# A state-space mixer with FFN: turning x and B to token partitions by a DRAM round trip and VectorE's block transposition in place of TensorE transposes

### What does this kernel compute?

```python
# x: (2, 512, 512); H = 64 heads of 64, state N = 128, 8 groups of 8 heads
def mixer(h):                                   # h = layernorm(x)
    proj = h @ in_proj_w.T                      # gate (4096) | x (4096) | B (1024) | C (1024) | dt (64)
    xBC  = silu(conv4(x | B | C) + conv_bias)   # depthwise causal convolution over tokens
    dt   = softplus(dt + dt_bias); dA = exp(-dt * exp(A_log))
    for t:                                      # per head, B and C shared by the 8 heads of a group
        state = state * dA[t] + dt[t] * x[t] (outer) B[t]
        y[t]  = state . C[t]
    y  = y + x * D
    yn = y * rsqrt(mean over group(y * y) + eps) * norm_weight * silu(gate)
    return yn @ out_proj_w.T
x = x + layernorm(mixer(layernorm(x)))
x = x + layernorm(down(silu(gate(h2)) * up(h2)))   # int4 weights with group scales, h2 = layernorm(x)
```

### What does the change do?

TensorE no longer transposes x and B. As soon as the convolution of an x or B tile of the next unit is done, SyncE stores the tile (128 channels by 512 tokens) to DRAM. For each chunk four DMAs, one for each 32 token rows of the destination, load it back with its 32x32 blocks in transposed order: of every block a row of 32 floats stays a row. VectorE's 32x32 transposition then turns the blocks, x from the landing tile into xdt (then multiplied in place by dt, whose table moves to the PSUM bank that the transposes used), and B into btok. Chunk 0 of a unit gets its x and its B by separate loads; the order of the tiles puts x first. B's blocks are transposed behind the matrix, and in the last step of a unit the matrix comes behind the projection's slot. wo is loaded in two halves of the size, and ScalarE splits the weights behind z_hi except in the step c = 1. Not shown: names, semaphores, the first unit's own order of loads and stores, and the buffers of the first wo.

```diff
-TILES = [(True, 0), (True, 1), (True, 2), (False, 0), (True, 3), (True, 4), (True, 5), (False, 1), (False, 2), (False, 3)]
+WE, CUM, DEC = range(3)
+
+
+
+TILES = [(True, 2), (True, 3), (True, 4), (False, 0), (True, 5), (True, 0), (True, 1), (False, 1), (False, 2), (False, 3)]
...
+BY_TOKEN = [0, 1, 2, 4, 5]
+NBT = len(BY_TOKEN)
+EARLY = CT
 SPLIT_AT = [1, 1, 2, 2, 3, 3, 5, 5, 6, 6]
-WO_AT = [2, 2, 6, 6]
+WO_AT = [1, 1, 5, 5]
...
+    xs_dram = nc.dram_tensor("xs_dram", [NU * NBT, P, L], F32, kind="Internal").ap()
+    xs_blocks = xs_dram.rearrange("(u k) (i b) (c j a) -> u c j b k i a", k=NBT, i=4, c=NC, j=4)
...
-        wo_raw = sb("wo_raw", [P, CT, DM], F32, mix)
+        wo_raw = sb("wo_raw", [P, 2, DM], F32, mix)
...
+        land = sb("land", [P, NBT, Q], F32, mix)
...
-        B_OP, B_XT, B_S, B_YD, B_YO = bank[3:8]
+        B_OP, B_DT, B_S, B_YD, B_YO = bank[3:8]
+        dt_tab = B_DT.rearrange("p (u c h) -> p u c h", u=NU, c=NC)
...
+            def store_x(u, b, k):
+
+                n = BY_TOKEN[k]
+                sp.wait_ge(xc_done, u * NTILE + n + 1)
+                sp.dma_start(xs_dram[u * NBT + k], xc[:, b, TILES[n][1], :]).then_inc(s_xs[k], 16)
+
+            def load_x_blocks(u, c, q, part):
+
+                ks = range(NBT) if c > 0 else range(EARLY) if part == 0 else range(EARLY, NBT)
+                for k in ks:
+                    sp.wait_ge(s_xs[k], (u + 1) * 16)
+                wait(sp, bt_done, q)
+                for j in range(4):
+                    sp.dma_start(land[j * 32:(j + 1) * 32, ks[0]:ks[-1] + 1, :].rearrange("p k i -> p (k i)").rearrange(
+                        "p (k i a) -> p k i a", i=4, a=32), xs_blocks[u, c, j, :, ks[0]:ks[-1] + 1]).then_inc(s_land[part], 16)
...
             def body(g):
                 for b, c, u, q, more, gn, bn in steps(g):
+                    if more and c == 1:
+                        store_x(u + 1, bn, 0)
+                    if more and c == 2:
+                        store_x(u + 1, bn, 1)
+                        store_x(u + 1, bn, 2)
                     if c < NC - 2:
                         load_cum(g, b, c + 2, u, q + 2)
                         load_ecum(g, b, c + 2, u)
+                        load_x_blocks(u, c + 2, q + 2, 0)
                     elif more:
                         load_cum(gn, bn, c + 2 - NC, u + 1, q + 2)
-                        load_ecum(gn, bn, c + 2 - NC, u + 1)
+                        if c == 2:
+                            store_x(u + 1, bn, 3)
+                            load_x_blocks(u + 1, 0, q + 2, 0)
+                            store_x(u + 1, bn, EARLY)
+                        else:
+                            load_x_blocks(u + 1, 0, q + 1, 1)
+                            load_ecum(gn, bn, c + 2 - NC, u + 1)
+                            load_x_blocks(u + 1, 1, q + 2, 0)
                     st = b * NC + c
                     if not last_group(g):
                         for n in range(NTILE):
                             if SPLIT_AT[n] == st + 1:
                                 load_w(g + 1, n)
-                        if st == 0:
-                            load_wo(g + 1)
+                        if st in (0, 3):
+                            load_wo(g + 1, (0, 1) if st == 0 else (2, 3))
...
-                pe.wait_ge(bt_done, min(q + 2, NU * NC))
+                pe.wait_ge(sm_done, min(q + 2, NU * NC))
...
-                wait(pe, bt_done, q)
                 wait(pe, ms_done, q - 1)
-                nc.tensor.matmul(B_S[:, 0:Q], xc[:, b, 0, s], xc[:, b, 1, s], start=True, stop=True)
-                nc.tensor.transpose(B_S[:, Q:2 * Q], xc[:, b, 0, s], ident).then_inc(st_done, 1)
-                wait(pe, xdt_done, q)
-                for k in range(CT):
-                    last = nc.tensor.transpose(B_XT[:, k * P:(k + 1) * P], xc[:, b, 2 + k, s], ident)
-                last.then_inc(xt_done, 1)
+                nc.tensor.matmul(B_S[:, 0:Q], xc[:, b, 0, s], xc[:, b, 1, s], start=True, stop=True).then_inc(st_done, 1)
...
-                    slot(SLOTS[c][0] if more else [], bn, u + 1)
-                    if not last_group(g):
-                        for n in range(NTILE):
-                            if SPLIT_AT[n] == b * NC + c:
-                                split_w(g + 1, n)
-                        for k in range(CT):
-                            if WO_AT[k] == b * NC + c:
-                                split_wo(g + 1, k)
+                    slot(SLOTS[c][0][:1] if more else [], bn, u + 1)
+                    if c == 1:
+                        splits(g, b * NC + c)
                     if last_group(g):
                         for t in tiles_in_part(3, [b * NC + c - 1]):
                             copy_x2(t)
                     act.wait_ge(z_done, q + 1)
                     wait(act, op_done, q)
                     nc.scalar.activation(z_hi[:], zbuf[:], ACT.Copy).then_inc(z_hi_done, 1)
+                    slot(SLOTS[c][0][1:] if more else [], bn, u + 1)
+                    if c != 1:
+                        splits(g, b * NC + c)
                     slot(SLOTS[c][1] if more else [], bn, u + 1)
...
+            def operands(b, c, u, q):
+
+                nd = u * (NC - 1) + c
+                dve.wait_ge(s_land[0], (q + 1) * 64)
+                wait(dve, yd_done, q)
+                wait(dve, xw_done, nd)
+                nc.vector.transpose(xdt[:].rearrange("p h d -> p (h d)"), land[:, 0:CT, :].rearrange("p k i -> p (k i)")
+                                    ).then_inc(xt_done, 1)
+                dve.wait_ge(xt_done, q + 1)
+                nc.vector.tensor_tensor(xdt[:], xdt[:], dt_tab[:, u, c, :].unsqueeze(2).broadcast_to([P, HG, HD]), ALU.mult
+                                        ).then_inc(xdt_done, 1)
+            def state_operand(b, c, u, q):
+
+                dve.wait_ge(s_land[1], (u + 1) * 64)
+                wait(dve, dh_done, u * (NC - 1) + c)
+                nc.vector.transpose(btok[:], land[:, CT, :]).then_inc(bt_done, 1)
+
             def matrix(b, c, u, q):
 
-                nd = u * (NC - 1) + c
                 dve.wait_ge(st_done, q + 1)
-                wait(dve, dh_done, nd)
                 wait(dve, yl_done, q)
                 nc.vector.tensor_tensor(smask, B_S[:, 0:Q], mask4, ALU.mult).then_inc(sm_done, 1)
-                nc.vector.tensor_copy(btok[:], B_S[:, Q:2 * Q]).then_inc(bt_done, 1)
-                dve.wait_ge(xt_done, q + 1)
-                wait(dve, yd_done, q)
-                wait(dve, xw_done, nd)
-                nc.vector.tensor_tensor(xdt[:], B_XT[:].rearrange("p (h d) -> p h d", h=HG),
-                                        tab[:, u, DT, c, :].unsqueeze(2).broadcast_to([P, HG, HD]), ALU.mult
-                                        ).then_inc(xdt_done, 1)
                 dve.wait_ge(e_done, q + 1)
                 dve.wait_ge(sm_done, q + 1)
                 nc.vector.tensor_tensor(cumb[:, c % 2, :, :], cumb[:, c % 2, :, :], smask.unsqueeze(1).broadcast_to([P, HG, Q]), ALU.mult
                                         ).then_inc(m_done, 1)
 
+            operands(0, 0, 0, 0)
+            slot([ALL_CONV + 1], 0, 0)
             matrix(0, 0, 0, 0)
-            slot(range(ALL_CONV + 1, NTILE), 0, 0)
+            state_operand(0, 0, 0, 0)
+            slot([ALL_CONV + 2], 0, 0)
...
-                    if nxt := following(b, c, u, more):
+                    nxt = following(b, c, u, more)
+                    if nxt:
+                        operands(*nxt, q + 1)
+                    if nxt and c < NC - 1:
                         matrix(*nxt, q + 1)
+                        state_operand(*nxt, q + 1)
                     if first:
                         dve.wait_ge(s_scr, 32)
                     slot(SLOTS[c][0] if more else [], bn, u + 1)
+                    if nxt and c == NC - 1:
+                        matrix(*nxt, q + 1)
+                        state_operand(*nxt, q + 1)
...
```

More of the change, by code:

```diff
@@ L33 @@
 NU = NB * NG
-DT, WE, CUM, DEC = range(4)
-TILES = [(True, 0), (True, 1), (True, 2), (False, 0), (True, 3), (True, 4), (True, 5), (False, 1), (False, 2), (False, 3)]
+WE, CUM, DEC = range(3)
+TILES = [(True, 2), (True, 3), (True, 4), (False, 0), (True, 5), (True, 0), (True, 1), (False, 1), (False, 2), (False, 3)]
 BANKS = [0, 1, 2, 0, 1, 2, 0, 1, 2, 1]
@@ L146, in mixer_and_ffn @@
         hdec = sb("hdec", [P, HG, HD], F32, mix)
-        tab = sb("tab", [P, NU, 4, NC, HG], F32, mix)
+        tab = sb("tab", [P, NU, 3, NC, HG], F32, mix)
         par = sb("par", [P, NG, NPAR], F32, mix)
@@ L176, in mixer_and_ffn @@
         s_first = [sem(f"s_first{n}") for n in range(2, NTILE)]
-        s_woraw = sem("s_woraw")
+        s_woraw = [sem(f"s_woraw{i}") for i in range(CT)]
+        s_xs = [sem(f"s_xs{k}") for k in range(NBT)]
+        s_land = [sem(f"s_land{i}") for i in range(2)]
         s_cumb = [sem(f"s_cumb{i}") for i in range(2)]
@@ L250, in scale_of, with wo_piece, wo_landed, wo_sem @@
```

(52 more changed lines are left out.)

### What did one profiled run look like?

How to read it: one execution, slowest core, us unless ns; L and a number is a source line. 1 busy time by engine, 2 the same in 40 slices (tenths; PEclk the granted TensorE clock), 3 DMA queues, 4 the chain that set the end, 5 groups by cost and what they waited for, 6 DMA issues and landing times.

```text
span 1071.6 us, 17432 instructions
## 1 busy us (share of the span) xinstructions
PE 1024.5 (96%) x5576; PEld 836.7 (78%) x5576; DVE 847.7 (79%) x1328; ACT 673.9 (63%) x1269; POOL 725.7 (68%) x681
## 2 busy tenths in 40 slices
PE   5899999999999999999999999999999878999994
PEld 4678888888888888888888888888888756777883
DVE  6878777778787777777777878786878998888887
ACT  3766665757575667666756566665755545778653
POOL 5257666676676757675757685758574675899986
PEclk9999999999999999999999999999999988999998
DMA  6142325332433343324432433333223330222222
GB/s 246 60 118 74 101 59 133 80 89 66 122 89 80 69 119 90 79 76 116 99 86 68 134 97 77 85 104 98 71 59 89 96 95 9 73 77 71 67 60 79
DMA packets 114074, 95.35 MB, mean 89 GB/s; under 512 B 5313, under 2 KB 95553, under 8 KB 112961
## 3 DMA queue, kind: packets, MB, share of 16 engines
q1 hardware_dynamic: 113984, 94.24, 31.7%
HBM read 91.60 MB, written 2.62 MB: 88 GB/s over the span
## 4 chain that ended last, share of the span: by engine, by line
PE 84%; DVE 8%; POOL 4%; issue 2%; ACT 1%; DMA 1%; SPq 0%; DVEq 0%; POOLq 0%; ACTq 0%
PE pair L511 19%; PE pair L513 19%; PE pair L512 18%; PE pair L627 6%; PE pair L702 5%; PE pair L703 5%; PE pair L635 4%; PE pair L644 4%; POOL xin L1176 3%; PE pair L611 2%; PE pair L607 1%; DVE ln_st L1197 1%; DVE acc L1230 1%; POOL d_acc L1176 1%; PE pair L582 1%
## 5 line engine op out<-in xcount | busy, mean ns | idle before, releaser
L511 PE MATMUL pair<-xT_hi,w_hi 128*128 128x512 f32 x640 | 256.5, 401 | 3.6 <-DVE xc L1251 2.1
L1230 DVE SCALAR_TENSOR_TENSOR acc<-pair,par,acc 128x511 f32<-128x511 f32 (+2 forms) x288 | 215.3, 748 | 46.4 <-ACT acc L802 38.4
L513 PE MATMUL pair<-xT_hi,w_lo 128*128 128x512 f32 x640 | 250.6, 392 | 0.0
L512 PE MATMUL pair<-xT_lo,w_hi 128*128 128x512 f32 x640 | 249.7, 390 | 0.0
L1094 POOL TENSOR_TENSOR zbuf<-ybuf,gate 128x512 f32<-128x512 f32 x64 | 82.9, 1296 | 114.4 <-DVE ybuf L1390 106.7
L836 ACT ACTIVATE cumb<-cumb,tab 128x128 f32<-128x128 f32 x512 | 156.0, 391 | 0.0
L1108 POOL TENSOR_TENSOR z_lo<-zbuf,z_hi 128x512 fp32r<-128x512 f32 x64 | 82.7, 1292 | 97.5 <-ACT z_hi L912 97.5
L511 PEld LDWEIGHTS pair<-xT_hi,w_hi 128*128 128x128 f32 x640 | 120.6, 188 | 27.6 <-issue 4.7
L513 PEld LDWEIGHTS pair<-xT_hi,w_lo 128*128 128x128 f32 x640 | 120.5, 188 | 26.5
L512 PEld LDWEIGHTS pair<-xT_lo,w_hi 128*128 128x128 f32 x640 | 120.9, 189 | 23.6
L814 ACT ACTIVATE pair<-acc 128x512 f32<-128x512 f32 x93 | 54.9, 590 | 91.3 <-DVE acc L1230 91.3
(11 more groups left out here) (156 smaller groups left out, 2267.8 us busy)
## 6 DMA issues: line engine op xcount, KB each, us to landing
cumb<-cum_dram SPq DMA_DIRECT2D x64, 512.0 KB, 5.5
w_raw<-in_win SPq DMA_DIRECT2D x72, 256.0 KB, 3.0
ecum<-ecum_dram SPq DMA_DIRECT2D x96, 128.0 KB, 3.5
wo_raw<-in_wo SPq DMA_DIRECT2D x8, 1024.0 KB, 9.5
f_q<-in_gu_q SPq DMA_DIRECT2D x14, 512.0 KB, 3.4
f_q<-in_dn_q SPq DMA_DIRECT2D x14, 256.0 KB, 2.6
oacc<-in_x SPq DMA_DIRECT2D x8, 256.0 KB, 5.5
xin<-in_x SPq DMA_DIRECT2D x8, 256.0 KB, 4.1
```

Of the source, the lines that this page charges most:

```text
L511: nc.tensor.matmul(o, l_hi, r_hi, start=first, stop=False)
L512: nc.tensor.matmul(o, l_hi, r_lo, start=False, stop=False)
L513: return nc.tensor.matmul(o, l_lo, r_hi, start=False, stop=final)
L1230: last = nc.vector.scalar_tensor_tensor(out=acc[:, k % 2, d:L], in0=bank[BANKS[n]][:, 0:L - d], scalar=par[:, u // NB, p0 + TAPS - 1 - d:p ...
```

### How fast was the old version?

| | us |
|---|---|
| median of 3 runs | 1072.92 (1072.28 to 1072.99) |
| profiled execution, its own time | 1073.37 |
| its span in the trace | 1071.6 |
| PE busy | 1024.5 (96%) |
| DVE busy | 847.7 (79%) |
| POOL busy | 725.7 (68%) |
| ACT busy | 673.9 (63%) |
| DMA queue, share of 16 engines | 31.7% |
| chain that ended last | PE 84%, DVE 8%, POOL 4% |

### What happened to the run time?

Run time went down by 1.7%.

| | before | after |
|---|---|---|
| median, us | 1072.86 (1072.28 to 1072.99) | 1054.26 (1053.00 to 1054.71) |
| ratio, 95% interval | | 0.9829 (0.9818 to 0.9841) |
| span of the profiled execution, us | 1071.6 | 1052.1 |

A forecast was written before the change was run, and what follows sets the result against it. The prediction took TensorE as the limit, busy for all of 100 to 480 us. From 1073 us it took 30 us for the transposes and added 10 us for first and last unit: 1053 us, between 1040 and 1090 us.

The forecast's parts named there:

- The transposes' price: TensorE, each step: five transposes hold it 0.47 us; taken out of 64 steps, 30 us, all on the path.
- The two ends: First unit waits for its own round trip, 4 us; last unit's loads fall into short steps without projections, 6 us.
- The DMA load: DMA engines: 2,560 rows at 48 ns cost 7.6 us of each step of about 15 us, filling them to about 85%.
- the round trip before chunk 0: Before a unit's chunk 0: of 12 us, store takes about 2.0 us, four fifths of the blocks 6.1 us; it fits.
- The strongest way to the other side: Block loads at cumb's landing cost take 13.8 us, VectorE waits every step, about 1110 us; chance of slower 0.29.

### Why was the prediction right, and what its sum hid?

The change takes five TensorE transposes out of each of 64 steps and gives the work to the DMA engines and to VectorE. The prediction was 1053 us, 1054.26 us was measured, against 1072.86 us before. The main cause is TensorE's time: TensorE had been busy for all of the steady stretch, and with five unused transposes put back into the changed kernel it took 1077.04 us, with every middle step as long as in the kernel before. So, by the start of the last YD product, the transposes are worth 22.7 us, and everything else that the change does costs 4.0 us.

**The transposes' price was set too low, and one step in four does not pay it back.** The prediction read 0.47 us off the distance between the first transpose and the next projection and took 64 times that, 30 us. By the lengths of the steps they cost 0.54 to 0.56 us; the distance left out the scores ahead of them, whose start was followed by the transposes after 0.22 us and is now followed by the projection after 0.13 us. By that price 64 steps would give 36 us. But the steps c = 2 (the third of the four in a unit) kept 14.77 us (14.78 us before). The prediction had assumed that with TensorE busy for all of a stretch, all that is taken from TensorE comes out. That held here only as far as the slack of the next engine: the out-projection needs a PSUM bank that VectorE empties into the state hst, and before, hst was done 0.70 us ahead of it. Where the out-projection has to wait, it starts 0.15 us after hst, so that of the 0.70 us only 0.55 us could be used, no more than the transposes give back, and less by its weight load, which runs ahead of it where nothing waits.

**What overdrew the slack was not the work that was added, but the order on ScalarE, which the prediction did not price.** In the step c = 1 the change puts a tile's tanh behind z_hi, the high half of the out-projection's input, which waits for the out-projection before; VectorE waits for the tanh, TensorE for VectorE. By that hst ended 6.13 us after the start of the step, 0.42 us later than before (5.71 us), and the step c = 2 had nothing left of its 0.56 us. Without VectorE's transposition of x it stayed so (6.14 us, the step 14.75 us), and VectorE's wait for the tanh grew from 1.09 to 1.84 us; with the slot's two ScalarE passes ahead of z_hi hst came at 5.72 us, the step fell to 14.35 us and the kernel to 1050.01 us. The 0.13 us that are still missing (14.35 for 14.22 us) say that the slack was a little too short for the transposes alone.

**The two ends were right in size, and in cause only in part.** The prediction put 4 us on the first unit and 6 us on the last, for loads that come too late. Against 0.56 us gained in each step, the first unit fell short by 3.9 us, the steps from the last but one unit on by 5.7 us. In the first unit one late load is on the path: VectorE waited 2.80 us for the blocks of the second chunk, worked on with no pause above 0.1 us, and TensorE waited 0.72 us for VectorE.

```profile
71.10 0.71 DVE L1426 STREAM_TRANSPOSE xdt<-land 128x512 f32<-128x512 f32 x1 [2.80 <-DMA land<-xs_dram]
...
74.13 1.09 PE L685 MATMUL pair<-cumb,xdt 128*64 128x128 f32 x16 [0.72 <-DVE cumb L1444]
```

But VectorE's own added work weighs more. Without its transposition of x the kernel took 1050.01 us, 4.2 us less, nearly all of it at these two ends: the first unit was 2.0 us shorter, and TensorE's wait of 0.72 us was gone although the blocks still came late. With rows of 512 bytes, which lighten the loads, the kernel took 1053.17 us, within the range of the changed kernel, and the first unit was only 0.2 us shorter. What causes the other 1.9 us of the first unit stays open; without the transposition of x TensorE still waits 0.37 and 0.80 us for VectorE in it. In the last unit there are no projections, and no load came too late: VectorE works there from 821 to 858 us without a pause of more than 0.1 us, nowhere waits for a landing, and each of its steps, 9.5 to 10.1 us long, holds the added 0.70 us. TensorE is not the limit there: with the transposes put back the unit's first three steps took 29.44 us in place of 29.41 us, so taking them out bought nothing.

**The DMA load was set too high.** 48 ns for each packet, the mean before, gave 7.6 us of the engines' time in each step and a share of 85%. A step is 13.0 us on the mean and not 15 us, so that its own rate would even have given 93%. Between 100 and 480 us, for which the 85% were worked out, the share rose from 0.35 to 0.59, over the whole span from 31.7% to 50.0%: (0.500 x 1052.1 - 0.317 x 1071.6) us / 64 = 2.9 us in each step, stores included, or 16 ns for each packet added. Of the round trip before chunk 0 the prediction set the store at 2.0 us and the blocks at 6.1 us; the stores landed 3.6 us and the blocks 2.3 us after their issue. The strongest way to the other side, blocks as dear as the cum load by its landing, 13.8 us for a chunk, is off by more: each of a chunk's four DMAs landed 2.5 us after its issue.

The sum held because its errors cancel: the transposes gave 6 us more than 30 us by their price, and the unforeseen wait in the 13 steps c = 2 of the middle units took 7 us back. That part of the agreement is luck.

The Trainium skill's page "DMA: Bandwidth & Descriptors" (section "Specifications") wants transfers of at least 512 bytes for line rate. The runs agree in direction: cutting each row in four cost (0.500 x 1052.1 - 0.459 x 1051.4) us x 16 / 122,880 = 5.7 ns for each added packet. It did not change the time of the kernel.

The same skill's page "VectorE: DVE Perf Modes" (section "The three transpose paths") says that VectorE turns 32x32 blocks only and gives 311 ns for 128x128 in bf16. No run here turns bf16; in fp32 the trace has 0.30 us for B's 128x128 and 0.70 us for x's 128x512, and the kernel leaves the blocks' places to the load.

### What carries over to other kernels?

When an engine is busy for all of a stretch, work taken from it comes out as time only up to the slack of what it waits for next: list, for each place where that engine takes something over from another, how early it comes now, take off what the engine needs behind the release (0.15 us here), and compare that with what is saved. A move in the order of a second engine can use up this slack as well as added work can; leaving the added work out and watching whether the wait upstream grows by the same amount tells the two apart, and putting the order back settles it. Look at the stretches without filler work (first and last unit) by themselves, since there the added work can be paid in full, as VectorE's was in the last unit here.

### What was not expected of the hardware?

Rows of 128 bytes from DRAM were cheap for the DMA engines: 16 ns for each added packet on the mean, against a mean of 48 ns in the kernel before, with packets nearly all of 512 bytes and more. And five TensorE transposes of 0.27 us each by their rows cost the stream only 0.54 to 0.56 us together, so that here the duration of a row said little about its price; the distance between the starts of the instructions around it did.
